# Unrolled engine loops and two min-GRU gates kept in PSUM in a four-stage sequence kernel

## The diff under test

All `Fori` loops become Python loops, so that the same instructions stand once per iteration with constant addresses and counts. In the min-GRU, `sigmoid(gate)` and `sigmoid(proj)` are written over their own banks instead of into SBUF; the bank of `proj` gets a second buffer. ScalarE forms `min(sigmoid(hidden), 0.5)` as `sigmoid(-relu(-hidden))` in two operations, with the scan's gate between them, and VectorE's `min` goes. TensorE now waits for `value` (the multiplication by the update gate) where it waited for `fed` and `keep`.

```diff
 def steps(engine, step, count, tail):
-    with engine.Fori(peeled, SEQS) as b:
+    for b in range(peeled, SEQS):
...
-            with pe.Fori(0, ALL // (AHEAD * CH)) as b:        # layer norm; so too on ScalarE and VectorE
+            for b in range(0, ALL // (AHEAD * CH)):
...
-        cand, update, keep, gate, value, scan, mix = (
-            sb(name, [P, 2, 2, CH]) for name in "cand update keep gate value scan mix".split())
+        cand, gate, value, scan, mix = (
+            sb(name, [P, 2, 2, CH]) for name in "cand gate value scan mix".split())
-        bank = [[...(f"gru_bank{layer}{g}", [P, CH], F32)) for g in range(3)]
+        bank = [[...(f"gru_bank{layer}{g}", [P, CH], F32)) for g in range(2)]
+        keep = [[...(f"gru_keep{layer}{k}", [P, CH], F32)) for k in range(2)]
...
 # TensorE
-                        pe.wait_ge(s["fed"][layer], freed(t + 1))
-                        pe.wait_ge(s["keep"][layer], freed(t + 1))
-                        for g in range(3):
-                            last = nc.tensor.matmul(bank[layer][g][:], w[:, layer, g], h[layer][:, cols(t)],
+                        pe.wait_ge(s["value"][layer], freed(t + 1))
+                        pe.wait_ge(s["gated"][layer], freed(t))
+                        for g, to in enumerate((bank[layer][0], bank[layer][1], keep[layer][k])):
+                            last = nc.tensor.matmul(to[:], w[:, layer, g], h[layer][:, cols(t)],
                                                     start=True, stop=True)
 # ScalarE
-                        for to, name, g, scale in ((cand, "cand", 0, 1.0), (update, "update", 1, 1.0),
-                                                   (gate, "gate", 1, -1.0), (keep, "keep", 2, 1.0)):
-                            nc.scalar.activation(to[:, layer, k], bank[layer][g][:], ACT.Sigmoid, scale=scale
-                                                 ).then_inc(s[name][layer], 1)
+                        nc.scalar.activation(cand[:, layer, k], bank[layer][0][:], ACT.Relu, scale=-1.0
+                                             ).then_inc(s["below"][layer], 1)
+                        nc.scalar.activation(gate[:, layer, k], bank[layer][1][:], ACT.Sigmoid, scale=-1.0
+                                             ).then_inc(s["gate"][layer], 1)
+                        act.wait_ge(s["below"][layer], done(t))
+                        nc.scalar.activation(cand[:, layer, k], cand[:, layer, k], ACT.Sigmoid, scale=-1.0
+                                             ).then_inc(s["cand"][layer], 1)
+                        nc.scalar.activation(bank[layer][1][:], bank[layer][1][:], ACT.Sigmoid
+                                             ).then_inc(s["update"][layer], 1)
+                        nc.scalar.activation(keep[layer][k][:], keep[layer][k][:], ACT.Sigmoid
+                                             ).then_inc(s["keep"][layer], 1)
 # VectorE
-                    nc.vector.tensor_scalar(cand[:, layer, k], cand[:, layer, k], 0.5, None, ALU.min
-                                            ).then_inc(s["low"][layer], 1)
-                    dve.wait_ge(s["low"][layer], done(t))
...
-                    nc.vector.tensor_tensor(mix[:, layer, 1 - k], mix[:, layer, 1 - k], keep[:, layer, 1 - k],
+                    nc.vector.tensor_tensor(mix[:, layer, 1 - k], mix[:, layer, 1 - k], keep[layer][1 - k][:],
                                             ALU.mult).then_inc(s["gated"][layer], 1)
...
-                    nc.vector.tensor_tensor(value[:, layer, k], value[:, layer, k], update[:, layer, k], ALU.mult
+                    nc.vector.tensor_tensor(value[:, layer, k], value[:, layer, k], bank[layer][1][:], ALU.mult
                                             ).then_inc(s["value"][layer], 1)
...
-            with pe.Fori(0, PAIRS) as b:                      # experts; so too ScalarE and VectorE (1 to PAIRS)
+            for b in range(0, PAIRS):
...
-            with pe.Fori(0, SEQS) as b:                       # Mamba, twice; ScalarE, GpSimd and VectorE likewise
+            for b in range(0, SEQS):
```

More of the change, by code:

```diff
@@ L166, in _ @@
             act.preload_act_table_set("natural_log_exp_and_others")
-            with act.Fori(0, ALL // (AHEAD * CH)) as b:
+            for b in range(0, ALL // (AHEAD * CH)):
                 for m in range(AHEAD + 1):
@@ L191, in _ @@
                 nc.vector.memset(hs[64:128, :, 0:1], 0.0)
-            with dve.Fori(0, ALL // (AHEAD * CH)) as b:
+            for b in range(0, ALL // (AHEAD * CH)):
                 if shifted:
@@ L228, in min_gru @@
             arriving=dram["x"])
-        cand, update, keep, gate, value, scan, mix = (
-            sb(name, [P, 2, 2, CH]) for name in "cand update keep gate value scan mix".split())
-        bank = [[ctx.enter_context(nc.psum_tensor(f"gru_bank{layer}{g}", [P, CH], F32)) for g in range(3)]
+        cand, gate, value, scan, mix = (
+            sb(name, [P, 2, 2, CH]) for name in "cand gate value scan mix".split())
+        bank = [[ctx.enter_context(nc.psum_tensor(f"gru_bank{layer}{g}", [P, CH], F32)) for g in range(2)]
                 for layer in range(2)]
-        names = "gates cand update gate keep low fed value scan off gated h".split()
+        keep = [[ctx.enter_context(nc.psum_tensor(f"gru_keep{layer}{k}", [P, CH], F32)) for k in range(2)]
+                for layer in range(2)]
+        names = "gates below cand update gate keep fed value scan off gated h".split()
         s = {name: semaphores(ctx, nc, "gru", f"{name}_0 {name}_1") for name in names}
@@ L266, in _ @@
         def _(act):
-            prime(act, "cand update gate keep")
+            prime(act, "below cand update gate keep")
             def step(b, k, live):
@@ L309, in _ @@
         def _(dve):
-            prime(dve, "low fed value scan gated h")
+            prime(dve, "fed value scan gated h")
             def step(b, k, live):
@@ L554, in _ @@
             act.preload_act_table_set("gelu_and_others")
-            with act.Fori(0, PAIRS) as b:
+            for b in range(0, PAIRS):
                 for g in range(2):
@@ L601, in _ @@
             nc.vector.tensor_scalar(slots_before[:], index[:], float(P), None, ALU.mult)
-            with dve.Fori(0, SEQS) as b:
+            for b in range(0, SEQS):
                 for k in range(2):
@@ L733, in _ @@
                     result(0, 0)
-            with dve.Fori(1, PAIRS) as b:
+            for b in range(1, PAIRS):
                 for m in range(2 * GROUP):
@@ L878, in _ @@
             pe.wait_ge(s["folded"], 1)
-            with pe.Fori(0, SEQS) as b:
+            for b in range(0, SEQS):
                 for k in range(2):
@@ L1034, in _ @@
             act.preload_act_table_set("natural_log_exp_and_others")
-            with act.Fori(0, SEQS) as b:
+            for b in range(0, SEQS):
                 for k in range(2):
@@ L1123, in _ @@
                 pool.sem_inc(s[name], PRIME)
-            with pool.Fori(0, SEQS) as b:
+            for b in range(0, SEQS):
                 for k in range(2):
```

## What the kernel has to compute

```python
x = x + _L0_attn_ref(_layernorm(x), W0, W1)      # min-GRU, below
x = x + _L0_ffn_ref(_layernorm(x), ...)          # eight experts
x = x + _L1_attn_ref(_layernorm(x), ...)         # Mamba
x = x + _L1_ffn_ref(_layernorm(x), ...)          # local attention

def _log_g(x):
    return jnp.where(x >= 0.0, jnp.log(jax.nn.relu(x) + 0.5), -jax.nn.softplus(-x))
for W in (W0, W1):
    hidden, gate, proj = jnp.split(h @ W, 3, axis=-1)
    log_coeffs = -jax.nn.softplus(gate)
    log_values = -jax.nn.softplus(-gate) + _log_g(hidden)
    out = _heinsen_scan(log_coeffs, log_values)
    g = jax.nn.sigmoid(proj)
    h = g * out + (1.0 - g) * h
```

## Where the time went without the edit

| what | before |
|---|---|
| median of 3 runs | 1708.15 us (1707.87 to 1710.85) |
| profiled execution | 1707.46 us, span 1705.7 us |
| TensorE matmul busy | 1372.3 us (80%) |
| VectorE busy | 1242.1 us (73%) |
| ScalarE busy | 1084.1 us (64%) |
| GpSimd busy | 926.2 us (54%) |
| min-GRU, 34 to 112 us | VectorE 69.46, TensorE 51.19, ScalarE 30.76, GpSimd 30.83 us busy of 78.00; granted clock 0.82 |

### Profiler output for the unedited kernel

One profiled execution on the slowest core, in us unless ns is written; L12 is line 12 of the kernel. 1 busy time (PEld: TensorE's weight loads), 2 busy tenths in 40 slices (PEclk: granted clock), 3 DMA queues, 4 the chain that ended last, 5 costly groups with the idle time before them and its releaser, 6 DMA issues. The chain is left out here.

```text
span 1705.7 us, 24216 instructions
## 1 busy us (share of the span) xinstructions
PE 1372.3 (80%) x8131; PEld 736.6 (43%) x8150; DVE 1242.1 (73%) x1783; ACT 1084.1 (64%) x1847; POOL 926.2 (54%) x484
## 2 busy tenths in 40 slices
PE   6748078666677888888888678999999999999987
PEld 2216078422223333333333335555555555555553
DVE  2974145357699999989898298787878787878863
ACT  4423045378766666666665357888888888888863
POOL 0440624201688788888877067555555556565641
PEclk9867589888699999999999789999999999999999
DMA  1005321300000000003000011111111111111110
GB/s 63 0 1 96 127 58 56 104 9 1 3 0 1 1 1 0 1 1 130 1 1 0 15 44 44 33 37 34 34 37 31 40 27 41 33 46 33 37 26 25
DMA packets 48991, 54.09 MB, mean 32 GB/s; under 512 B 10434, under 2 KB 32116, under 8 KB 48500
## 3 DMA queue, kind: packets, MB, share of 16 engines
q1 hardware_dynamic: 46580, 47.98, 11.3%
q0 software_dynamic: 2304, 4.74, 0.8%
HBM read 20.15 MB, written 9.47 MB: 17 GB/s over the span
## 5 line engine op out<-in xcount | busy, mean ns | idle before, releaser
L1153 POOL TENSOR_TENSOR ssm_dbu<-ssm_dtu,ssm_b_all 128x1024 f32<-128x1024 f32 x128 | 299.3, 2360 | 40.1 <-ACT ssm_b_all L1077 39.8
L1784 POOL TENSOR_TENSOR at_direct<-at_direct,home_dt 128x1024 f32<-128x1024 f32 x64 | 152.5, 2383 | 307.6 <-DVE home_dt L1874 307.6
L940 PE MATMUL ssm_bank<-ssm_seen,ident 128*128 128x512 f32 x512 | 248.8, 609 | 37.6 <-POOL ssm_seen L1162 35.4
L1071 ACT ACTIVATE ssm_bank<-home_dt,ssm_decay 128x512 f32<-128x512 f32 x256 | 173.6, 691 | 73.7 <-DVE ssm_state L1260 72.5
L1260 DVE TENSOR_TENSOR_SCAN ssm_state<-ssm_bank,ssm_dbu 128x512 f32<-128x512 f32 x128 | 149.0, 1207 | 20.3 <-POOL ssm_dbu L1153 13.6
L1260 DVE TENSOR_TENSOR_SCAN ssm_state<-ssm_bank,ssm_carry,ssm_dbu 128x512 f32<-128x512 f32 x128 | 156.2, 1266 | 7.2 <-ACT ssm_bank L1071 4.2
L940 PEld LDWEIGHTS ssm_bank<-ssm_seen,ident 128*128 128x128 f32 x512 | 96.9, 193 | 123.1 <-issue 66.9
L1077 ACT ACTIVATE ssm_b_all<-ssm_bank 128x512 f32<-128x512 f32 x128 | 75.7, 591 | 99.3 <-PE ssm_bank L917 75.9
L1565 PE MATMUL at_two<-home_u,at_hs 128*128 128x512 f32 x256 | 129.2, 628 | 9.6 <-ACT at_kT L1712 5.6
L1789 POOL TENSOR_TENSOR home_u<-home_u,at_inv 128x1024 f32<-128x1024 f32 x64 | 121.4, 1897 | 18.6 <-DVE at_inv L1885 18.6
L1911 DVE TENSOR_REDUCE at_peak<-at_scores 128x8 f32<-128x1024 f32 x64 | 78.1, 1220 | 62.6 <-PE at_scores L1628 51.0
(11 more groups left out here) (238 smaller groups left out, 3358.7 us busy)
## 6 DMA issues: line engine op xcount, KB each, us to landing
at_v_mix<-at_v SPq DMA_DIRECT2D x112, 128.0 KB, 2.3
at_hs<-branch SPq DMA_DIRECT2D x64, 128.0 KB, 2.3
moe_w<-in_moe_w SPq DMA_DIRECT2D x16, 256.0 KB, 4.9
moe_to_experts<-moe_empty SPq DMA_DIRECT2D x10, 258.0 KB, 7.9
moe_slot_rows<-moe_to_experts SPq DMA_DIRECT2D x10, 258.0 KB, 2.8
x<-in_x SPq DMA_DIRECT2D x8, 256.0 KB, 3.9
moe_rows<-moe_from_experts SPq DMA_DIRECT2D x8, 256.0 KB, 4.6
home_dt<-in_turn SPq DMA_DIRECT2D x2, 1024.0 KB
```

The source lines that it names most:

```text
L940: last = nc.tensor.matmul(bank[Y0 + half][:], ident[:], seen[:, n % 2, half], start=False, stop=n == STATES - 1)
L1071: nc.scalar.activation(bank[DA0 + half][:], chunk_of(dt[:, half], t), ACT.Exp, scale=decay[:, half, n:n + 1]).then_inc(r[f"da{half}"], 1)
L1153: nc.gpsimd.tensor_tensor(dbu[:, i % RING], dtu[:, t % 2], b_all[:, i % 2:i % 2 + 1, :].broadcast_to([P, 2, CH]), ALU.mult).then_inc(r["db ...
L1784: nc.gpsimd.tensor_tensor(direct[:, n % TURNED], direct[:, n % TURNED], crossed[:, n % 2], ALU.add).then_inc(s["added"], 1)
```

## Measured

The kernel needs nearly the same time, 0.31% more.

The changed kernel takes 1712.14 us (median of 25 runs, 1710.53 to 1717.46) where the kernel before takes 1707.57 us (26 runs, 1704.25 to 1710.85): 1.0031 times as long, 95% interval 1.0025 to 1.0037. The profiled execution of the changed kernel has a span of 1713.9 us, more than its median, so its 8.2 us over the profiled execution of before overstate the difference.

What follows compares the result with a forecast made beforehand. VectorE set the min-GRU's pace, and the change tied TensorE to the step's end. Plus 8 to 9 us in the min-GRU, less 3 us from straight code, gave 1713.5 us, range 1703 to 1722 us.

Steps and rivals of the forecast that it cites:

- The direction: Whole kernel: slower by over 0.2%, chance 0.53; within 0.2% had 0.25, faster by over 0.2% had 0.22.
- the mechanism: Min-GRU: the next chunk's matmuls start only when the value is multiplied, and VectorE's next operation waits for them.
- the loss in the min-GRU: Min-GRU: sum over first, full and last steps, plus 8 to 9 us.
- the gain from straight code: All stages: Python loops in place of engine loops win 3 us.
- the new cycle: Min-GRU full step: matmuls, candidate, feed, VectorE's work in turn; 9.3 us at the full clock, 11.1 at the low, likelier one.
- VectorE's part: Min-GRU full step: feed 0.7 us, two mixings, two additions and second feed 3.4, multiplication 0.7.
- The first steps: Min-GRU, first three steps: longer by 3.5 us in all.
- The full steps: Min-GRU, five full steps: 1.3 us more in each, 6.5 us in all.
- the last ones: Min-GRU, layer 1 steps at the end: gain about 1 us.
- its three ScalarE operations: Min-GRU candidate on ScalarE: about 1.75 us where one operation took 0.6.
- The saving on VectorE: Min-GRU: two multiplications with a PSUM operand lose perhaps 0.5 us a step of what they pay beside GpSimd.

## Afterwards

### Why the prediction was right, and where two errors met

The prediction was 1713.5 us and slower; the kernel measured 1712.14 us against 1707.57, 0.31% slower. The direction and the mechanism held; two terms, the loss in the min-GRU and the gain from straight code, were each too small, and they have opposite signs. Below, a full step of the min-GRU is one in which both layers are at work, from one multiplication by the update gate to the next; there are five.

**The main cause.** The changed min-GRU releases its PSUM banks late. Before the change TensorE could start the next chunk's matmuls as soon as VectorE had read the candidate's bank and ScalarE the gates. Since the update gate now lives in its bank until VectorE multiplies with it, the matmuls, ScalarE's three operations for the candidate (`min(sigmoid(hidden), 0.5)`) and VectorE's work of a step follow each other, and VectorE waits 3.4 us in each full step. The min-GRU grew from 93.9 to 104.4 us. With the update gate in SBUF again and the early release restored, all else as changed, it took 93.9 us and the kernel 1700.7 us; that most of the loss hangs on this release is shown. Not all of it does: the full steps were then 8.87 us and so shorter than before the change, but the first three chunks still took 26.3 us against 22.3, mainly from the candidate, the table load and the clock, whose parts in the changed kernel are worked out below.

**The clock decides what the release costs.** The prediction said that in the new cycle TensorE idles so long that the matmuls of layer 0 run at the low clock level, and took 11.1 us for a step at that level and 9.3 us at the high one. After 3.4 us of idle time they took 4.5 us, as assumed (a mixture, as the step's rows show: a chunk at the low level throughout took 5.5 us), and the step 10.55 us; the missing 0.5 us lies in VectorE's part, whose operations begin 0.6 us after each other and not 0.7 (4.3 us from the feed to the end of the multiplication, not 4.8). With three useless matmuls a step in the idle time the granted clock was 1.00 in place of 0.82, the matmuls took 2.8 us, and the step 8.85 us, shorter than the 9.7 to 9.8 us before the change and the same as with the early release (8.87). So in the full steps the late release by itself is more than paid for by the work taken off VectorE; with matmuls slowed by the low level on the path, it isn't. The clock itself was hardly better before the change: its mean over the full steps was 0.87 then and 0.84 after, and the layer 0 matmuls took 4.5 us in three of those steps then too. But VectorE did not wait for them then; the late release is what puts them on the path. The run with those useless matmuls, 1704.0 us for the kernel, shows that. It does not make the whole min-GRU shorter than before (95.5 against 93.9 us), for the first three chunks got no such matmuls and take 29.1 us. The Trainium skill tells of such gaps, there left by waits for DMA, on the page TensorE: Matmul & The Clock Gate, section HAM oscillation: a wait that comes back in every tile throttles the clock again each time. The granted clock agrees, which falls to 0.50 and returns to 1.00 in every full step of the changed kernel.

**The first steps were mis-sized.** I gave the first three chunks 3.5 us more; they took 6.4 us more (from the first matmul to the multiplication of chunk 2: 22.3 us before, 28.7 after). The full steps took 4.3 us more where I had 6.5, and the last ones 0.2 us less where I had 1. By the rows of the two traces the 6.4 us are 1.9 of later starts of the matmuls, 1.8 of the longer candidate chain (0.6 a chunk), 1.4 of slower matmuls (5.1 and 5.5 us in the second and third chunk, where they took 4.5; the granted clock from 28 to 57 us was 0.71 and had been 0.82) and 1.3 of the activation table. The table was missing in the forecast altogether: the relu comes first now and needs no load after the layer norm, so that the load for the sigmoid moves from idle time to behind the relu. With the load alone moved back to the start the first chunk was 1.3 us shorter and the min-GRU 2.5 us. The Trainium skill, page ScalarE: Activation LUTs, section Table sets: the hidden batching unit, says that cheap functions such as relu are in every set and that each set has one expensive anchor; the trace agrees, for the relu needed no load and the first sigmoid behind it did, 1.28 us.

**The candidate has a share.** The prediction counted its three ScalarE operations as 1.75 us where one took 0.6; they measured 1.7 (82.90 to 84.58). With the minimum given back to VectorE the min-GRU took 98.5 us, 5.9 us less than in the changed kernel, of which 3.6 us again lie in the first three chunks; about 1.3 us of these are the table load, which that run puts back beside the first matmuls. The shares of release and candidate can't be added, for both are parts of the same cycle: with the early release, the full steps with the long candidate chain took 8.87 us each, less than the 9.7 before.

**Straight code was worth twice what I gave it.** I counted 3 us for Python loops in place of the engine loops, from VectorE's issue time in the experts and because no gap shows at the loops' boundaries in the min-GRU. Alone it made the kernel 5.4 us faster (1702.2 us, ratio 0.9962, 0.9946 to 0.9978). Looking at the boundaries was the wrong test. In the experts VectorE's issue time before its copies of weights fell from 12.6 to 5.2 us and TensorE's waits for them from 4.9 to 1.5 us, and the stage became 2.4 us shorter; the two later layer norms gained 0.8 us each, though I had seen no gap between their two iterations. Another 1.7 us of that trace's gain are matmuls of one min-GRU chunk that ran at the high clock level there (2.8 us where they took 4.5), perhaps by chance. Both kernels with straight code, with and without the new min-GRU, have 756 instructions less, 23460 against 24216, and the register and branch instructions of the loops are among those gone; that these are what costs is likely, but was not tried apart from the loops.

**The sum.** A gain of 6 us and a loss of 12 us by the two ratios (0.9962 and 1.0071) make the measured 5 us. I had a gain of 3 and a loss of 8 to 9. The nearness of the predicted time, 1.4 us, owes much to the two errors cancelling, and that is luck.

**The saving on VectorE was real.** VectorE's two multiplications by the update gate take 1.27 us for the pair with the gate in PSUM, beside a GpSimd addition. With the gate in SBUF, in the kernel with the early release, they take 1.98 us beside such an addition and 1.28 us in chunk 2, where no GpSimd operation runs. The Trainium skill, page SBUF — State Buffer, section SBUF: two separate sides, has a VectorE operation with two SBUF inputs and a GpSimd operation wait for each other; moving one input to PSUM agrees with that by these 0.7 us. It bought little here, because VectorE had become the engine that waits.

### What to carry to other kernels

Before a result is left in its PSUM bank, write down who must now read it before the bank can be filled again, and add up the cycle that this closes: here 0.37 us saved on each pair of operations came with a release that cost 10 us of the kernel. Where such a cycle leaves TensorE idle for some microseconds a step, price its matmuls at both clock levels, for the answer may turn on that alone. And a change of order among ScalarE's functions can move a table load onto the path; look for it in the first use.

### What the hardware showed that I had not expected

- Steps of one and the same code took 9.0, 10.3, 11.4, 9.1 and 11.4 us when the minimum was on VectorE, as the layer 0 matmuls took 2.8, 4.2, 5.5, 2.8 and 5.5 us, while the changed kernel repeated 10.4 to 10.6 us with a change of level within each step. The mean of 10.2 us hides that. With straight code alone one chunk's matmuls took 2.8 us after 2.25 us of idle time, where they took 4.5 us before the change after the same idle time.
- More work made the kernel faster: 18 extra matmuls took 8.9 us off the min-GRU (104.35 to 95.46).
- The Mamba scan, the same straight code in all kernels, took 485.9 and 485.6 us in the two profiles whose other stages have engine loops, and 488.9 to 489.9 us in the six profiles of kernels with straight code throughout. Mean granted clocks from 470 to 940 us were 0.98 and 0.96 in the first group and 0.97 in the second and don't tell them apart. One profile of each kernel is not enough to say whether straight code gives back 4 us here, and no run was made for it; this stays open.
